# Two changes of order in the step of a 16-head attention: output product before scores on TensorE, heads before maximum on VectorE

## The edit

No instruction is added or taken away. On TensorE the output product of tile i-1 comes before the scores of tile i+2; it waits for the heads of tile i-1. On VectorE the residual comes first, and the heads of tile i come between the masking and the maximum of tile i+2; they wait for the inverse denominators of tile i. The steps of both layers 1 and 3 are changed, as both come from the same function.

```diff
@@ -900,10 +900,10 @@
                     turn_probs(i, j)
                     if not ahead:
                         fill(0, 6)
+                    if not first:
+                        output(i - 1)
                     if ahead:
                         scores(i + 2)
-                    if not first:
-                        output(i - 1)
                     values(i)
                 pe.wait_ge(xt_done, NG * n + 1)
                 query(0, True)
@@ -1826,12 +1826,13 @@
                                              op0=ALU.mult, op1=ALU.add).then_inc(x_done, 1)
 
                 def step(i, j, first=False, ahead=True):
+                    if not first:
+                        residual(i - 1)
                     if ahead:
                         bound(i + 2, j)
+                    heads(i)
+                    if ahead:
                         maxima(i + 2, j)
-                    if not first:
-                        residual(i - 1)
-                    heads(i)
                     if not first:
                         next_stats(n, i - 1)
                 for g in range(NG):
```

## What the kernel has to compute

```python
x = x + jnp.tanh(g_xattn[3]) * _L3_xattn_ref(_layernorm(x, axis=-1), ctx_1024, ctx_1024, mask, ...)

def _L3_xattn_ref(query, key, value, mask, wq_kernel, wq_bias, ...):
    q = split_heads(query @ wq_kernel + wq_bias)
    k = split_heads(key @ wk_kernel + wk_bias)
    v = split_heads(value @ wv_kernel + wv_bias)
    scores = jnp.einsum('bhqd,bhkd->bhqk', q, k) / jnp.sqrt(jnp.float32(HD))
    scores = jnp.where(m == 0, jnp.float32(-1000000000.0), scores)
    attn = jax.nn.softmax(scores, axis=-1)
    out = jnp.einsum('bhqk,bhkd->bhqd', attn, v)
    out = out.transpose(0, 2, 1, 3).reshape(b, -1, D)
    return out @ wo_kernel + wo_bias
```

## Where the time went without the edit

| what | value |
|---|---|
| median of 3 runs | 2018.11 us (2017.21 to 2020.7) |
| profiled execution: time, span | 2007.31 us, 2005.5 us |
| TensorE busy, share of the span | 1868.8 us, 93% |
| VectorE, ScalarE, GpSimd busy | 71%, 54%, 36% |
| chain that ended last, share of TensorE | 80% |
| TensorE busy in 400 to 410 us (layer 1) | 10.00 us, granted clock 1.00 |
| TensorE busy in 1770 to 1780 us (layer 3) | 10.00 us, granted clock 1.00 |
| masked scores, VectorE L1810 | 1.23 us per tile |

### Profiler output for the unedited kernel

How to read it: one execution, slowest core, us unless ns; L and a number is a source line. 1 busy time by engine, 2 the same in 40 slices (tenths; PEclk the granted TensorE clock), 3 DMA queues, 4 the chain that set the end, 5 groups by cost and what they waited for, 6 DMA issues and landing times.

```text
span 2005.5 us, 35094 instructions
## 1 busy us (share of the span) xinstructions
PE 1868.8 (93%) x11630; PEld 1573.8 (78%) x11630; DVE 1420.0 (71%) x2404; ACT 1083.3 (54%) x1979; POOL 712.7 (36%) x735
## 2 busy tenths in 40 slices
PE   7989996999999999999999999999998996798993
PEld 4669996777888888888888888888767996686993
DVE  4867776778777777777777777777766664776674
ACT  4348884666555555555555555555424773473771
POOL 3013442464443443543534435434002232252331
PEclk8999998999999999999999999999989998899997
DMA  4056763001100000000001011031105542103554
GB/s 124 1 154 193 205 191 108 2 2 32 32 16 31 31 16 31 31 16 31 17 30 31 16 31 31 16 108 55 44 22 158 146 142 68 41 2 110 171 144 140
DMA packets 113579, 138.96 MB, mean 69 GB/s; under 512 B 15332, under 2 KB 101606, under 8 KB 113504
## 3 DMA queue, kind: packets, MB, share of 16 engines
q1 hardware_dynamic: 105952, 121.70, 20.1%
q0 software_dynamic: 7552, 16.24, 2.9%
HBM read 117.22 MB, written 24.90 MB: 71 GB/s over the span
## 4 chain that ended last, share of the span: by engine, by line
PE 80%; DVE 10%; ACT 4%; issue 3%; DMA 2%; SPq 0%; ACTq 0%; DVEq 0%; POOL 0%; POOLq 0%
PE ps L677 43%; PE ps L936 10%; PE ps L937 10%; PE ps L938 10%; PE ps L684 2%; PE ps L872 1%; ACT ps L1565 1%; DVE xs L1770 1%; ACT wsplit L1526 1%; DVE bn L1683 1%; PE ps L1136 1%; DVE wsplit L2136 1%; DVE lnx L1672 1%; DVE h_lo L2117 1%; ACT h_hi L1569 1%
## 5 line engine op out<-in xcount | busy, mean ns | idle before, releaser
L677 PE MATMUL ps<-h_hi,wsplit 128*128 128x512 f32 (+3 forms) x2016 | 589.2, 350 | 1.8 <-DVE xT L1903 1.3
L677 PEld LDWEIGHTS ps<-h_hi,wsplit 128*128 128x128 f32 x2016 | 367.2, 188 | 48.2 <-DVE xT L1903 1.7
L677 PE MATMUL ps<-h_lo,wsplit 128*128 128x512 f32 (+3 forms) x1008 | 352.4, 350 | 0.0
L563 POOL TENSOR_TENSOR wsplit<-wraw,zero 128x256 fp32r<-128x256 f32 (+2 forms) x160 | 150.9, 960 | 500.8 <-PE ps L938 411.0
L1447 ACT ACTIVATE lnx<-ps 128x512 f32<-128x512 f32 x384 | 229.0, 597 | 107.6 <-PE ps L938 63.8
L677 PE MATMUL ps<-xTh,wsplit 128*128 128x256 f32 (+2 forms) x992 | 254.8, 311 | 8.1 <-DVE h_lo L2117 4.2
L1903 DVE TENSOR_TENSOR xT<-xT,ps 128x1024 f32<-128x1024 f32 x124 | 151.5, 1222 | 121.8 <-PE ps L677 121.8
L1456 ACT ACTIVATE h_act<-h_act 128x512 f32<-128x512 f32 x192 | 120.8, 629 | 207.8 <-DVE h_act L1881 207.7
L1460 ACT ACTIVATE h_hi<-ps 128x512 fp32r<-128x512 f32 x256 | 152.6, 596 | 146.4 <-PE ps L677 145.2
L2117 DVE TENSOR_TENSOR h_lo<-ps,h_hi 128x256 fp32r<-128x256 f32 (+2 forms) x248 | 117.7, 474 | 151.3 <-ACT h_hi L1569 150.3
L1890 DVE TENSOR_TENSOR ps<-h_act,ps 128x512 f32<-128x512 f32 x256 | 177.5, 694 | 44.9 <-PE ps L938 30.9
(11 more groups left out here) (289 smaller groups left out, 3632.0 us busy)
## 6 DMA issues: line engine op xcount, KB each, us to landing
wraw<-in_L_w SPq DMA_DIRECT2D x124, 512.0 KB, 3.9
wraw<-in_L_ffn_Wg SPq DMA_DIRECT2D x32, 256.0 KB, 2.7
wraw<-in_L_ffn_Wu SPq DMA_DIRECT2D x32, 256.0 KB, 3.0
wraw<-in_L_ffn_Wd SPq DMA_DIRECT2D x32, 256.0 KB, 3.6
x_tok<-lnx SPq DMA_DIRECT2D x12, 512.0 KB, 3.9
lnx<-y_tok SPq DMA_DIRECT2D x12, 512.0 KB, 6.1
y_tok<-lnx SPq DMA_DIRECT2D x3, 2048.0 KB, 13.8
wat<-in_attn SPq DMA_DIRECT2D x16, 256.0 KB, 4.9
```

The source lines that it names most:

```text
L563: return pool.tensor_tensor(out_, in_, zero[:, :].to_broadcast(shape), ALU.add)
L677: return pe.matmul(out_, lhsT, rhs, start=start, stop=stop)
```

## Timing with the edit

Slower: a run takes 1.1% more time than it did.

The kernel takes 2042.22 us (median of 4 runs, 2035.65 to 2044.64) against 2018.31 us before. The ratio on record is 1.0108, with a 95% interval of 1.0095 to 1.0122, which is 19 to 25 us more.

A forecast was written before the change was run, and what follows sets the result against it. TensorE was taken to bound the kernel before at 4.65 us a step, the new ring after at 5.67; fourteen turns add 14.3 us a layer, less 0.3, so 28 us for both: 2046 us, range 2037 to 2055.

The forecast's parts named there:

- Slower, by a ring and not by more work: Both 16-head attention layers: no instruction added, but VectorE's new order closes a ring; 28 us slower, chance of slower 0.93.
- The length of a turn: Ring over VectorE, GpSimd and ScalarE: durations of 5.40 us plus handing over, 5.67 us a step against 4.65.
- handing-over time: Between the ring's links: about 0.08 us from the maxima to GpSimd, some 0.04 us at each of five other places.
- The number of turns: Fourteen turns a layer, from heads(0) to heads(14): 79.4 us against 65.1, or 14.3 more.
- 0.3 us back at the last step: End of each layer's loop: the last two steps have no maxima and tile 15 is further on, so 0.3 us less.
- a microsecond: TensorE in the changed steps: it was to idle a microsecond a step.
- TensorE's new order saves something that is hidden: Output product before the scores on TensorE: what this order saves is hidden by TensorE's idle microsecond a step.
- The way to a faster time: Ring does not bind as links overlap; weight-load waits of 5.6 us per layer saved: 2007 us; over 0.2% faster, chance 0.04.

## Looking back

### Why the prediction was right, and where its sum was off

**The main cause.** Moving VectorE's heads ahead of its maximum closed a ring over three engines. ScalarE takes the exponentials of tile i+1 ahead of the inverse denominators of tile i; the heads of tile i need that inverse; the maximum of tile i+2 now waits for the heads; GpSimd's subtraction waits for the maximum, and the next exponentials for the subtraction. One turn is one step, and a turn takes 5.38 us where TensorE had bounded the step at 4.65 us. With this move alone on the kernel before, the fourteen steps of a layer took 75.3 us instead of 65.1, as in the changed kernel, and the ratio was 1.0100 (1.0083 to 1.0117). The changed kernel's is 1.0108 (1.0095 to 1.0122).

**Slower, by a ring and not by more work: right.** The prediction forecast 2046 us, from 2037 to 2055, and 2042.22 us was measured. The number is closer than its working deserves: the steps lose 19.7 us, which on 2018.31 us gives 2038 us, just inside the range. The other 4 us of the median are found in no step, and the four runs spread over 9 us (2035.65 to 2044.64). The prediction named this ring link by link, and the chain of waits after consists of it: GpSimd's subtraction 38.3%, the maximum 21.5%, the exponentials 21.1%, nothing of TensorE. Leaving out GpSimd's subtraction for half of the heads took the ratio from 1.0108 to 1.0052 in the changed kernel and left the kernel before where it was (0.9994, 0.9984 to 1.0003).

**The length of a turn: 5.67 us forecast, 5.38 us measured.** This is the term that was mis-sized. The forecast added full durations and a handing-over time at each link. From start to start the links are shorter wherever the next instruction is on the same engine: the heads have a duration of 0.42 us, and the maximum starts 0.34 us after them; the exponentials have 1.06 us, and the logarithm starts 0.97 us after them; the logarithm of 0.37 us is followed after 0.39 us, with 0.02 between them for the 0.04 of the forecast; it needs the logarithm's result, and there is no overlap. (The forecast's own terms add to 5.68 us; it wrote 5.67.) Between engines the forecast fits: 1.28 us measured from maximum to subtraction for 1.30 forecast, and 1.94 for 1.94 from subtraction to exponentials. The Trainium skill, page "Perfetto Trace Analysis", section "Optimizing Scalar/DVE Operations", says of the access overhead of ScalarE and VectorE instructions that its write-acknowledgement half is in the profiled latency but overlaps with the next instruction; on the 0.34 us for a duration of 0.42, the trace agrees. The trace of before showed it too, in a maximum whose end, at 373.51 us, lies behind the start of the next instruction, the heads at 373.43 us:

```profile
372.29 1.22 DVE L1816 TENSOR_REDUCE smax<-sc 128x16 f32<-128x1024 f32 x1
373.43 0.41 DVE L1820 TENSOR_TENSOR ot<-ps,rden 128x256 f32<-128x256 f32 x1
```

**The number of turns: right.** From the heads of tile 0 to those of tile 14 there are fourteen, at 14 x 0.73 = 10.2 us per layer, not 14.3. The forecast gave 0.3 us back at the last step, and the measured last step was shorter by 0.32 us (3.85 for 4.17 us). Both layers together lose 19.7 us in their steps; 28 us were forecast. TensorE idles 0.63 us a step (8.82 us busy in 10 us), where the forecast had a microsecond.

**TensorE's new order saves something that is hidden: not shown, and its price was missed.** The waits of the weight loads for issue fall from 5.6 us over 21 times to 3.3 us over 10 (385 to 440 us), but that is no saving by TensorE's order. The 0.33 us a step have moved, from ahead of the values to ahead of the scores. The 0.20 us a step ahead of the queries have gone into a longer wait, 0.85 us, for the masking. With VectorE's part of the change alone, and TensorE in its old order, the waits for issue were 3.3 us over 10 times as well. Nor does a trace show that these waits cost time before, as the products were busy for 10.00 of 10.00 us. The Trainium skill, page "TensorEngine Tiling (Array Packing)", section "Key Properties", says that a change of tiling mode drains TensorE; the trace agrees at the change from the output product to the scores (0.33 us), but lists no wait at the next change, from the scores to the values. What the prediction put at nothing is the price of this order. With the output product ahead of the scores as the only change, the ratio was 1.0075 (1.0058 to 1.0092): the scores come one product later, and two rings close. One goes from the scores over masking, maximum, residual and heads to the output product and back to the scores, 5.35 us, and bound that run. The other goes from the scores over masking, queries, transposes and output product back to the scores. It stays at 5.15 us in the changed kernel even when VectorE takes the maximum ahead of the heads again: the ratio was then still 1.0052 (1.0035 to 1.0069).

**The way to a faster time: did not happen.** It supposed that the ring does not bind, because its links overlap, and that the waits of the weight loads are saved. The links do overlap, but by 0.3 us a turn, and 5.38 us are still more than 4.65. With the ring over the subtraction open (the maximum ahead of the heads again), the step was 5.15 us and not below 4.65, since TensorE waited 0.58 us a step for the masking ahead of the queries.

**How the parts share the loss.** TensorE's part is the output product ahead of the scores; VectorE's is the residual ahead of the masking and the heads ahead of the maximum. They do not add up. TensorE's part alone costs most of what both cost, VectorE's part alone at least as much as both, as the longest ring sets the step. All steps are from the middle of the loops; the last column is the time of the fourteen steps of both layers and of the two last steps, less that of before, worked out from the traces.

| kernel | us a step (layer 1, 3) | ratio to before | in the steps, us |
|---|---|---|---|
| before | 4.69, 4.69 | 1 | 0 |
| both parts (the changed kernel) | 5.38, 5.38 | 1.0108 (1.0095 to 1.0122) | 19.7 |
| heads ahead of the maximum only | 5.38, 5.38 | 1.0100 (1.0083 to 1.0117) | 20.0 |
| VectorE's part only | 5.62, 5.62 | 1.0115 (1.0088 to 1.0141) | 24.2 |
| TensorE's part only | 5.37, 5.31 | 1.0075 (1.0058 to 1.0092) | 16.1 |
| both, maximum ahead of the heads again | 5.15, 5.11 | 1.0052 (1.0035 to 1.0069) | 11.1 |
| both, subtraction left out for 8 of 16 heads | 5.15, 5.11 | 1.0052 (1.0035 to 1.0069) | 11.2 |
| before, subtraction left out for 8 of 16 heads | 4.69, 4.69 | 0.9994 (0.9984 to 1.0003) | 0.0 |

The 5.62 us of VectorE's part alone are a further ring: the residual ahead of the masking waits 1.99 us for an output product that stands behind the scores, and the next queries, scores and output product wait for that masking. TensorE's new order cures just that one: with it the step is 5.38 us. The difference of 4 us to the run with the heads moved alone is read from the traces; the intervals of the two ratios overlap.

**What stays open.** No run gave the queries a place of their own, so that they need not wait for the masking; whether the new orders would gain anything then is not shown. Why the steps of layer 3 are 0.05 us shorter than those of layer 1 in three of the kernels stays open, and so does where the median's other 4 us arise.

### What to carry to other kernels

Before moving an instruction on one engine, write down what each engine's order makes it wait for, and follow the waits round until they come back to the same instruction one step later: the longest such ring, summed from start to start and not by durations, sets the step once it is longer than the busiest engine's work. An engine that works off its program in order closes rings that the data do not ask for; here two independent instructions of VectorE, 0.42 and 1.22 us, changed places, and 0.73 us a step were lost. A move that cures one wait must be checked against the waits of every engine behind it, as rings do not add up: the next longest takes over.

### What was not expected of the hardware

- Neighbours on one engine can start ahead of the profiled end of the instruction before: 0.34 us after heads with a duration of 0.42 us, and 0.97 us after exponentials with 1.06 us. An exponential that needs the logarithm ahead of it started 0.39 us after it, with a duration of 0.37 us. Between the engines of the ring there were 0.03 to 0.07 us from the profiled end to the start.
- Half the elements took 1.04 of the 1.90 us of GpSimd's subtraction, so by an estimate from these two sizes 0.18 us of it do not shrink with them (2 x 1.04 less 1.90).
- TensorE at 8.82 us busy in 10 us had the granted clock at 1.00, as at 10.00 us busy before the change.
